# Feed-forward of a sandwich transformer block: only the inner norm is transposed, the outer one is made from it with per-token ratios sent through DRAM, and the attn product moves one block earlier

## What was changed

The outer norm `x4` is no longer computed and transposed. Only `l5`, the inner norm without gain and shift, goes through TensorE's transposes. The ratio sqrt(v + eps * (v + eps)) / sqrt(v + eps) of each token is written to a row in DRAM and read back to all 128 partitions as `ratio_all`; VectorE multiplies the transposed `l5` in PSUM by it (`x4_turned`), and the bias that ScalarE added to the transposed outer norm is added in `xa_sum`. Two of the seven steps of the factors on GpSimd become one instruction, and the others go to VectorE or disappear. The transposes move from blocks 4 and 6 to block 3, the attn product from block 7 to block 6, and down(4) from block 6 to block 7. The attn product writes PSUM banks of its own. The load of x moves to an earlier place, and on ScalarE the high part of w2 moves behind those of `xa`. Left out below are the declarations, the loads of the first expert and the lines of the attention's last batch on ScalarE that place the same calls.

```diff
@@ -171,9 +174,9 @@
 
         HB, Y, M = A[0:2], A[2:4], [W[2], W[3], W[0], W[1]]
 
-        def bank(e, m):
-
-            return M[m % KH] if is_first(e) else M[m]
+        def attn_bank(e, d):
+
+            return M[d] if is_first(e) else M[KH + d]
 
 
         uvw_raw = u[:, :, :].rearrange("p e t -> p (e t)")[:, 0:KH * (2 * E + S)].rearrange(
...
@@ -341,9 +347,17 @@
 
             def load_x(e):
                 sp.wait_ge(l5_ready, e)
-                sp.wait_ge(x4_ready, e)
                 for m in range(2):
                     sp.dma_start(xf[:, 2 * m:2 * m + 2, :], xe_v[m, e]).then_inc(xf_loaded, 16)
+
+            def spread_ratio(e):
+
+                wait_apart(sp, (aw_loaded, 16), (ratio_ready, e + 1), (x4T_ready, 2 * e))
+                sp.dma_start(bass.AP(tensor=ratio_row.tensor, offset=0, ap=[[1, P], [P, TH]]), ratio[:, :],
+                             allow_slow_non_contiguous=True
+                             ).then_inc(ratio_stored, 16)
+                sp.wait_ge(ratio_stored, 16 * (e + 1))
+                sp.dma_start(ratio_all[:, :], ratio_row[0, :].partition_broadcast(P)).then_inc(ratio_loaded, 16)
 
             def load_w1(e):
                 sp.wait_ge(w1_ready, NQ * e)
...
@@ -391,20 +406,29 @@
             load_w1(1)
             store_half(0)
             load_half(1)
+            spread_ratio(1)
             load_w2(1)
             store_half(1)
             load_residual(0)
             sp.wait_ge(x2_stored, 32 * B)
             load_x(2)
             load_w1(2)
+            spread_ratio(2)
             load_w2(2)
+            load_x(3)
             store(0)
-            with sp.Fori(2, NX - 1) as e:
+            with sp.Fori(2, NX - 2) as e:
                 load_residual(e - 1)
-                load_x(e + 1)
                 load_w1(e + 1)
+                spread_ratio(e + 1)
                 load_w2(e + 1)
+                load_x(e + 2)
                 store(e - 1)
+            load_residual(NX - 3)
+            load_w1(NX - 1)
+            spread_ratio(NX - 1)
+            load_w2(NX - 1)
+            store(NX - 3)
             load_residual(NX - 2)
             store(NX - 2)
             load_residual(NX - 1)
...
@@ -527,30 +551,17 @@
                         normalise(b + 1, h)
                         normalise_once(b + 1, h)
                 else:
-                    factors(0)
+                    token_rates(0)
                 rates(b, 0)
                 if ahead:
                     finish(b, 0)
 
-            def factors(e):
-
-                pool.wait_ge(xstats_ready, e + 1)
-                pool.wait_ge(x4_ready, e)
-                n = 6 * e
-                var = xmv[:, :, 1:2]
-                nc.gpsimd.tensor_tensor(e1[:, :, :], var, eps[:, 0:TH, :], ALU.add).then_inc(eln_steps, 1)
-                pool.wait_ge(eln_steps, n + 1)
-                nc.gpsimd.tensor_tensor(e3[:, :, :], e1[:, :, :], eps[:, 0:TH, :], ALU.mult).then_inc(eln_steps, 1)
-                pool.wait_ge(eln_steps, n + 2)
-                nc.gpsimd.tensor_tensor(e3[:, :, :], e3[:, :, :], var, ALU.add).then_inc(eln_steps, 1)
-                pool.wait_ge(eln_steps, n + 3)
-                nc.gpsimd.tensor_tensor(e4[:, :, :], e3[:, :, :], mhalf[:, 0:TH, :], ALU.pow).then_inc(e4_ready, 1)
-                nc.gpsimd.tensor_tensor(e2[:, :, :], e1[:, :, :], mhalf[:, 0:TH, :], ALU.pow).then_inc(eln_steps, 1)
-                pool.wait_ge(eln_steps, n + 4)
-                nc.gpsimd.tensor_tensor(e5[:, :, :], xmv[:, :, 0:1], e2[:, :, :], ALU.mult).then_inc(eln_steps, 1)
-                pool.wait_ge(eln_steps, n + 5)
-                nc.gpsimd.tensor_tensor(e6[:, :, :], zero[:, 0:TH, :], e5[:, :, :], ALU.subtract
-                                        ).then_inc(eln_steps, 1)
+            def token_rates(e):
+
+                wait_apart(pool, (consts_loaded, 32), (spread_steps, 2 * (e + 1)), (ratio_ready, e))
+                nc.gpsimd.tensor_tensor(rate[:, :, :].rearrange("p r t -> p (r t)"),
+                                        spread[:, :, :].rearrange("p r t -> p (r t)"), mhalf[:, :, 0], ALU.pow
+                                        ).then_inc(rate_ready, 1)
 
             def result(e):
 
...
@@ -574,9 +585,9 @@
                     w2_low(e, 0)
                     w2_low(e, 1)
                     finish(B - 1, 0)
+                if not last:
+                    token_rates(e + 1)
                 w2_low(e, 2)
-                if not last:
-                    factors(e + 1)
                 if first:
                     rates(B - 1, 1)
                 w2_low(e, 3)
...
@@ -784,30 +790,15 @@
                         xn(b + 1, 2)
                         xn(b + 1, 3)
 
-            def outer(e):
-
-                act.wait_ge(eln_steps, 6 * (e + 1))
-                act.wait_ge(etr_done, 4 * e)
-                for t in range(TH):
-                    last = nc.scalar.activation(x4[:, t, :], xf[:, t, :], ACT.Identity, bias=e6[:, t, :],
-                                                scale=e2[:, t, :])
-                last.then_inc(x4_ready, 1)
-
-            def turned(e, m):
-
-                k = m % KH
-                act.wait_ge(etr_done, 4 * e + m + 1)
-                if m >= KH:
-                    act.wait_ge(xa_ready, 2 * e)
-                    nc.scalar.activation(xa[:, k, :], bank(e, m)[:, :], ACT.Identity,
-                                         bias=col[:, C_AB + k:C_AB + k + 1]).then_inc(x4T_ready, 1)
-                else:
-                    act.wait_ge(attn_done, 2 * e)
-                    act.wait_ge(l5T_ready, 2 * e)
-                    gain, shift = col[:, C_FG + k:C_FG + k + 1], col[:, C_FB + k:C_FB + k + 1]
-                    nc.scalar.activation(l5_hi[:, k, :], bank(e, m)[:, :], ACT.Identity, bias=shift, scale=gain)
-                    nc.scalar.activation(l5T[:, k, :], bank(e, m)[:, :], ACT.Identity, bias=shift, scale=gain
-                                         ).then_inc(l5_staged, 1)
+            def turned(e, k):
+
+                act.wait_ge(etr_done, 2 * e + k + 1)
+                act.wait_ge(attn_done, 2 * e)
+                act.wait_ge(l5T_ready, 2 * e)
+                gain, shift = col[:, C_FG + k:C_FG + k + 1], col[:, C_FB + k:C_FB + k + 1]
+                nc.scalar.activation(l5_hi[:, k, :], M[k][:, :], ACT.Identity, bias=shift, scale=gain)
+                nc.scalar.activation(l5T[:, k, :], M[k][:, :], ACT.Identity, bias=shift, scale=gain
+                                     ).then_inc(l5_staged, 1)
 
             def xa_high(e, d):
                 act.wait_ge(xa_staged, 2 * e + d + 1)
...
@@ -879,18 +870,14 @@
                     if last:
                         continue
                     if f == 4:
-                        outer(e + 1)
-                    if f == 5:
                         turned(e + 1, 0)
                         turned(e + 1, 1)
+                    if f == 5:
                         w1_high(e + 1, 0)
-                    if f == 6:
-                        turned(e + 1, 2)
-                        turned(e + 1, 3)
                 if not last:
-                    w2_high(e + 1, 0)
                     xa_high(e + 1, 0)
                     xa_high(e + 1, 1)
+                    w2_high(e + 1, 0)
                 y_evict(e, 0)
                 if not last:
                     w1_high(e + 1, 1)
...
@@ -1144,12 +1131,14 @@
                                                     ALU.subtract).then_inc(small_split, 1)
                         if n == 5:
                             xstats(0)
+                            spreads(0)
                         if n in (6, 11, 12, 14):
                             w1_low(0, (6, 11, 12, 14).index(n))
                         if n == 7:
                             inner(0)
                         if n == 13:
                             l5_low(0)
+                            x4_turned(0)
                         if n == 15:
                             xa_sum(0, 0)
                             xa_sum(0, 1)
...
@@ -1171,8 +1160,6 @@
                     xn_low(b + 1, 3)
 
             def xstats(e):
-                dve.wait_ge(eln_steps, 6 * e)
-                dve.wait_ge(l5_ready, e)
                 dve.wait_ge(xf_loaded, 32 * (e + 1))
                 for t in range(TH):
                     last = nc.vector.bn_stats(xraw6[:, t, :], xf[:, t, :])
...
@@ -1182,14 +1169,27 @@
                     last = nc.vector.bn_aggr(xmv[:, t, :], xraw6[:, t, :])
                 last.then_inc(xstats_ready, 1)
 
+            def spreads(e):
+
+                var = xmv[:, :, 1]
+                wait_apart(dve, (xf_loaded, 32), (xstats_ready, e + 1), (rate_ready, e))
+                nc.vector.tensor_scalar(spread[:, 0, :], var, EPS, None, ALU.add).then_inc(spread_steps, 1)
+                dve.wait_ge(spread_steps, 2 * e + 1)
+                nc.vector.scalar_tensor_tensor(spread[:, 1, :], spread[:, 0, :], EPS, var, ALU.mult, ALU.add
```

(113 more changed lines are left out.)

## The program it belongs to

```python
def _layernorm(x, axis=-1, eps=1e-05):            # outer norm
    m = jnp.mean(x, axis=axis, keepdims=True); v = jnp.var(x, axis=axis, keepdims=True)
    return (x - m) / jnp.sqrt(v + eps)

def _L0_ffn_ref(x, ln_g, ln_b, attn_w, attn_b, gate_w, w1, b1, w2, b2, next_w, next_b):
    x_flat = x.reshape(4096, 256)
    # inner norm: rsqrt(var + 1e-5) of the already normalised x, with gain and shift
    x_attn = _layernorm(x_flat, ln_g, ln_b) @ attn_w + attn_b + x_flat
    g = x_attn.reshape(2, 8, 256, 256)            # 8 experts, 512 tokens each
    h = gelu(einsum('metd,edf->metf', g, w1) + b1)    # 256 -> 1024
    y = einsum('metf,efd->metd', h, w2) + b2          # 1024 -> 256
    return gelu(y @ next_w + next_b).reshape(4, 1024, 256)

x = x + _layernorm(attn_part(_layernorm(x)))      # a gated attention, 4 batches of 1024 tokens
x = x + _layernorm(_L0_ffn_ref(_layernorm(x), ...))
```

## Where the time went without the edit

| | before |
|---|---|
| median of 3 runs | 658.51 us (657.85 to 659.02) |
| span of the profiled execution | 655.5 us |
| PE busy | 612.8 us (93%) |
| DVE busy | 502.8 us (77%) |
| ACT busy | 405.1 us (62%) |
| POOL busy | 305.5 us (47%) |

### Profiler output for the unedited kernel

One profiled execution on the slowest core, in us unless ns is written; L12 is line 12 of the kernel. 1 busy time (PEld: TensorE's weight loads), 2 busy tenths in 40 slices (PEclk: granted clock), 3 DMA queues, 4 the chain that ended last, 5 costly groups with the idle time before them and its releaser, 6 DMA issues.

```text
span 655.5 us, 9840 instructions
## 1 busy us (share of the span) xinstructions
PE 612.8 (93%) x3024; PEld 512.2 (78%) x3024; DVE 502.8 (77%) x919; ACT 405.1 (62%) x694; POOL 305.5 (47%) x343
## 2 busy tenths in 40 slices
PE   1789999999999999999999999999999999999994
PEld 0568888877888877888887888878887877878783
DVE  4799967879867789957788868777677777767765
ACT  2667354666435674526574435588786878778853
POOL 2775402567403765404865002845554544536333
PEclk9999999999999999999999999999999999999998
DMA  8400100204000103001005005243343443444202
GB/s 267 147 11 28 37 1 0 65 0 129 1 1 29 37 0 128 0 0 63 1 32 162 1 2 176 72 154 129 98 128 103 137 146 96 133 126 143 77 0 98
DMA packets 39328, 48.49 MB, mean 74 GB/s; under 512 B 2048, under 2 KB 36352, under 8 KB 39168
## 3 DMA queue, kind: packets, MB, share of 16 engines
q1 hardware_dynamic: 38144, 46.47, 21.7%
q10 hardware_dynamic: 1152, 1.63, 0.9%
HBM read 38.65 MB, written 9.44 MB: 73 GB/s over the span
## 4 chain that ended last, share of the span: by engine, by line
PE 69%; DVE 14%; issue 8%; ACT 4%; POOL 4%; DMA 2%; SPq 0%; DVEq 0%; ACTq 0%; POOLq 0%
PE A L56 15%; PE A L58 14%; PE A L57 14%; PE W L56 7%; PE W L58 7%; PE W L57 7%; DVE kt L1075 2%; DMA u<-in_uvw 2%; PE W L1530 2%; DVE xa_lo L1216 2%; DVE v_lo L1056 2%; DVE kn_lo L1061 1%; ACT kn_hi L674 1%; DVE h_lo L1221 1%; POOL xres L506 1%
## 5 line engine op out<-in xcount | busy, mean ns | idle before, releaser
L674 ACT ACTIVATE kn_hi<-kt 128x512 fp32r<-128x512 f32 x64 | 40.5, 632 | 109.3 <-DVE kt L1075 104.9
L56 PE MATMUL A<-kn_hi,v_lo 128*128 128x512 f32 x256 | 100.4, 392 | 2.3 <-DVE kn_lo L1061 2.1
L58 PE MATMUL A<-kn_hi,v_hi 128*128 128x512 f32 x256 | 99.7, 389 | 0.0
L57 PE MATMUL A<-kn_lo,v_hi 128*128 128x512 f32 x256 | 99.6, 389 | 0.0
L1221 DVE TENSOR_TENSOR h_lo<-h,h_hi 128x512 fp32r<-128x512 f32 x64 | 57.0, 893 | 27.8 <-ACT h L824 27.6
L569 POOL TENSOR_TENSOR w_lo<-w_raw,w_hi 128x512 fp32r<-128x512 f32 x32 | 47.1, 1474 | 65.7 <-ACT w_hi L851 65.7
L823 ACT ACTIVATE h_hi<-A,b1c 128x512 fp32r<-128x512 f32 x64 | 44.8, 699 | 36.0 <-PE A L58 36.0
L1070 DVE SCALAR_TENSOR_TENSOR kt<-W,bias 128x512 f32<-128x512 f32 x64 | 43.8, 685 | 28.4 <-PE W L58 27.8
L56 PEld LDWEIGHTS A<-kn_hi,v_lo 128*128 128x128 f32 x256 | 48.0, 188 | 15.1 <-issue 3.1
L1061 DVE TENSOR_TENSOR kn_lo<-kt,kn_hi 128x512 fp32r<-128x512 f32 x64 | 48.6, 759 | 13.6 <-ACT kn_hi L674 11.4
L56 PE MATMUL A<-xa_hi,w_lo 128*128 128x512 f32 x128 | 52.0, 406 | 6.0 <-DVE xa_lo L1216 5.8
(11 more groups left out here) (183 smaller groups left out, 1761.2 us busy)
## 6 DMA issues: line engine op xcount, KB each, us to landing
w_raw<-in_w SPq DMA_DIRECT2D x16, 1024.0 KB, 5.4
xres<-in_x SPq DMA_DIRECT2D x8, 512.0 KB, 3.5
x_dram<-xres SPq DMA_DIRECT2D x8, 512.0 KB, 2.9
xf<-x_dram SPq DMA_DIRECT2D x16, 256.0 KB, 3.6
xr<-x_dram SPq DMA_DIRECT2D x16, 256.0 KB, 2.8
out<-xr SPq DMA_DIRECT2D x14, 256.0 KB, 2.3
xin<-in_x SPq DMA_DIRECT2D x3, 1024.0 KB, 5.8
u<-in_uvw SPq DMA_DIRECT2D x1, 1152.0 KB, 13.2
```

The source lines that it names most:

```text
L56: nc.tensor.matmul(out, w_lo, x_hi, start=start, stop=False)
L57: nc.tensor.matmul(out, w_hi, x_lo, start=False, stop=False)
L58: return nc.tensor.matmul(out, w_hi, x_hi, start=False, stop=stop)
L674: nc.scalar.activation(kn_hi[:, n % KR, :], kt[:, n % 2, :], ACT.Copy).then_inc(kn_hi_ready, 1)
```

## Measured

The edit cost 8.9% of the run time.

The changed kernel takes 716.24 us (715.42 to 717.23, 4 runs) against 658.5 us in the same comparison: ratio 1.0893, 95% interval 1.0877 to 1.0909, 57.7 us slower. The forecast was 649.0 us, faster. The profiled execution spans 712.7 us, at a mean granted clock of 0.950 against 0.997 before.

The account below looks back on a forecast made before the run. TensorE was taken to set the time in the feed-forward. 7.0 us from transposes plus 3 us from the xa wait, less about 0.5 us for the first expert's start, took 658.5 to 649.0 us, range 644.5 to 656.0.

Parts of the forecast that it names:

- the trip of the ratios: Ratios through DRAM in the feed-forward: counted as costing nothing, having the time of blocks 1 to 5 to finish.
- the place in the queue: DMA of the ratios: they might arrive behind the w1 load, one way to 665 us; chance of slower 0.08.
- adverse case: Late ratios or VectorE's longer row make TensorE wait some 2.0 us more per expert: 665 us, chance of slower 0.08.
- The other half: Late in an expert, VectorE's longer row ends about 2.0 us late and TensorE waits; 665 us, chance of slower 0.08.
- The 7.0 us of transposes: TensorE chain: eight of sixteen transposes per expert go, 0.87 us each run of eight, 7.0 us over eight experts.
- 0.5 us on the first expert: Start of the first expert: a loss of about 0.5 us, taken off the gain.
- The wait for the low part of xa: TensorE at the head of an expert: 5.8 us over seven experts, about 3 us counted as gained.
- the collision: VectorE late in an expert: operations taking 1.70 and 1.79 us while GpSimd works on SBUF may be hit again.

## Looking back

### Why the prediction was wrong

**Main cause, missed: the store of the ratios to DRAM.** The forecast counted nothing for the trip of the ratios, which "has the time of blocks 1 to 5 to finish". That step failed. The trip takes about 15 us (10.96 us for the store of 2 KB, 4.4 us for the read back, in the expert followed in the trace; the stores of all experts took 7.3 to 11.0 us) and there were 8.5 us for it: from 531.9 us, when the ratios stood in SBUF, to 540.4 us, when VectorE could have used them. What makes it long is the shape of the store, 512 single elements of 4 bytes: with the same 2 KB stored as 128 runs of 16 bytes, the read could be issued 1.4 us after the store, and the kernel took 672.6 us instead of 716.2 us. Those 43.6 us are about three quarters of the 57.7 us that the change lost (the two kernels were measured beside kernels before of 658.5 and 657.4 us, so this is good to about 1 us). Issued ahead of the 1 MB load of w1 the slow store still took 7.9 to 10.7 us and the kernel 714.3 us; so it was not the place in the queue, which was the forecast's idea of how the ratios might come late. Whether the count of the runs, their length or the order of their addresses decides is not shown; they changed together.

**How a late 2 KB costs 8 us per expert.** VectorE works in program order, and the product that needs the ratios has two low parts of h behind it. It waits 38.0 us in seven experts, and TensorE runs dry behind it for 31.5 us. In one of these experts TensorE waits 3.32 us and, three matmuls later, 2.40 us, and its granted clock is then 0.60 and 0.55 on average over the 12 us from the second wait on: some 17 matmuls run at the 1.2 GHz level, 0.43 us apart instead of 0.23 us, which costs 3.4 us per expert. The forecast had waits of 2.0 us per expert in its adverse case and no price for the clock; per expert the time went from 30.4 to 39.1 us. With the wait removed (a product with ones) the kernel took 668.9 us and the clock was 1.00 again from 460 to 620 us. The Trainium skill, "TensorE: Matmul & The Clock Gate", What's actually happening, says that the throttled state is the default and activity releases it; the trace agrees, with 0.55 behind the waits and 1.00 once the matmuls had run on.

**The adverse case was named, with the wrong size and chance.** The forecast's way to a slower kernel was: "the ratios arrive behind the w1 load, or the longer row on VectorE ends about 2.0 us late", 665 us, with a chance of 0.08 for slower. The direction was right, and the 716 us measured lie far above it; the place behind the w1 load was not the reason. A DMA of which no row existed in the trace before was given no duration at all; it needed a range, and that range a share of the chances. The other half, that the longer row of work on VectorE ends late, is the smaller part of the loss: it is in what follows.

**The 7.0 us of transposes: removed, but given back.** The forecast took 0.87 us per expert for eight transposes fewer. They are gone (64 instructions fewer). Without any transfer of the ratios the kernel still took 666.0 us, 8.5 us more than before, where the forecast says 649. Two causes were isolated from there. In the first expert the inner norm was moved ahead of the attention's residual sum on VectorE. There it waited 4.4 us for the norm's factors from GpSimd (`rate`) and held the residual sum that TensorE needed: 4.3 us of wait for TensorE and a mean granted clock of 0.91 over 40 us. The old order in that expert alone gave 659.9 us, 6.1 us back. The forecast had put 0.5 us on the first expert.

**The wait for the low part of xa: the collision was named, but a gain was counted where there was none.** The forecast took 3 us of this wait of 5.8 us as gained and said that VectorE might again be slowed by GpSimd. Without the transfers of the ratios the wait grew to 7.7 us. The change starts GpSimd's low part of w2 just when VectorE writes the low parts of xa, which take 2.37 us, against 1.79 us in the kernel before and 1.28 us with GpSimd out of the way. Moving the high part of w2, which GpSimd waits for, behind the eviction of y on ScalarE gave 659.9 us, 6.1 us back, and a wait of 0.3 us at most. The Trainium skill, "SBUF — State Buffer", SBUF: two separate sides, says that GpSimd and VectorE share one pair of ports by an exclusive lock; the trace agrees, the low parts being 1.09 us longer beside a w2 operation of 1.59 us.

**What is left.** The two repairs act in different experts and on different waits; if they add up, an estimate from the three runs is 666.0 - 6.1 - 6.1 = 653.8 us, with the ratio left out of the computation. With the ratio computed and stored in runs of 16 bytes the same estimate is 672.6 - 6.1 - 6.1 = 660.4 us, which is still above the 657.4 us of the kernel before. Neither was run. With the high part of w2 moved, an expert took 29.8 us against 30.4 us before, where 0.87 us from the transposes and 0.6 us from the shorter wait for xa would give 1.5 us. The transposes there wait 0.7 us per expert for the inner norm, most of what is missing; that was not isolated.

### What to carry to other kernels

A small transfer is priced by its access pattern, not by its bytes: where no row of the trace has that pattern, give it a range of many microseconds, and store in the order that SBUF has, with the consumer doing the reordering. The Trainium skill, "DMA: Bandwidth & Descriptors", Rules for kernel authors, says that a strided last dimension becomes one descriptor per element and should be made contiguous; the runs agree: 512 small packets for the store against 128, and 10.96 against 1.42 us for the same 2 KB. And where an engine works in program order, an instruction that waits for a transfer belongs behind those that the critical engine needs (advice from these waits; the order was not tried here). A stall of TensorE can be paid again in its clock, as the 3.4 us behind 5.7 us of waits show.

### What the runs showed of the hardware

The slow store's packets end long before it has landed. DMA packets of the changed kernel, 532 to 543 us, first by count, then in windows (last two columns: DMA share, GB/s):

```profile
DMA packets 577, 0.14 MB, mean 12 GB/s; under 512 B 544, under 2 KB 544, under 8 KB 577
...
q1 hardware_dynamic: 577, 0.14, 5.3%
```

```profile
533.00:534.00 1.00, 1.00 (x6) 0.80 (x5) 1.00 (x3) 0.82 (x2) 0.00 (x0) 1.00 0.19 2
534.00:536.00 2.00, 2.00 (x10) 1.65 (x9) 0.50 (x2) 1.87 (x4) 0.00 (x0) 1.00 0.00 0
536.00:542.00 6.00, 6.00 (x28) 4.83 (x27) 4.10 (x12) 5.32 (x9) 1.88 (x2) 1.00 0.00 0
```

Of the 544 small packets 512 are the ratios; with runs of 16 bytes a window with one such store has 160, 384 fewer, which is 512 - 128. The last of them is seen at about 533.3 us, none from 534 to 542 us, and yet the read that waits for the semaphore is issued only at 542.97: over 9 us pass with no packet of the store in the trace. With the runs of 16 bytes that time is about 0.3 us (last packet by 486.5, read issued at 486.84 us). With the ratios ahead of the w1 load, 528 packets under 512 bytes and no others fall into the 8.1 us of the store, and they too are all seen in its first 1.5 us; so no other transfer stands in its way there. The Trainium skill, "DMA: Bandwidth & Descriptors", Anatomy of one DMA — SWDGE (gpsimd) path, says of a DMA issued from GpSimd that its semaphore is updated only when the last byte is confirmed in the target memory, and that this is most of a fixed cost of about 2 us. This store was issued from SyncE. The trace agrees that its time lies behind the packets, but here that time is over four times as long, and the measurement decides. Why 512 elements take so much longer than 128 runs was not isolated.
